# Hiding the steps between the stages of a four-layer graph network: halves, groups of ten blocks and two DMA queues

**Trace summary.** How to read it: one execution, slowest core, us unless ns; L and a number is a source line. 1 busy time by engine, 2 the same in 40 slices (tenths; PEclk the granted TensorE clock), 3 DMA queues, 4 the chain that set the end, 5 groups by cost and what they waited for, 6 DMA issues and landing times.

```text
span 8770.1 us, 257760 instructions
## 1 busy us (share of the span) xinstructions
PE 5988.9 (68%) x98007; PEld 5258.2 (60%) x98008; DVE 4988.7 (57%) x7173; ACT 2154.1 (25%) x5352; POOL 4222.6 (48%) x4193
## 2 busy tenths in 40 slices
PE   2666666666666666666567787882999599767775
PEld 1444445444544454445457777772999599756664
DVE  5777778777877777777769999995000100200001
ACT  1444444434444444344412222220000000000000
POOL 1777777777777777777527777772000000000000
PEclk6777777777777777777769999996999799889998
DMA  7788778887888888878638888885777577599998
GB/s 214 242 263 249 246 242 264 247 246 243 260 250 249 247 252 260 244 245 248 185 132 294 295 294 296 294 296 143 269 255 250 170 259 260 174 182 177 180 175 147
DMA packets 2133107, 2068.82 MB, mean 236 GB/s; under 512 B 1327507, under 2 KB 1761971, under 8 KB 2132355
## 3 DMA queue, kind: packets, MB, share of 16 engines
q1 hardware_dynamic: 1784138, 1461.21, 59.1%
q10 hardware_dynamic: 248592, 443.28, 15.1%
q0 software_dynamic: 100000, 158.60, 5.7%
HBM read 1257.86 MB, written 634.57 MB: 216 GB/s over the span
## 4 chain that ended last, share of the span: by engine, by line
POOL 34%; issue 22%; PE 17%; SPq 11%; DVE 10%; DMA 4%; POOLq 1%; ACT 1%; DVEq 1%; ACTq 0%
POOL recB L1242 32%; PE pG L1849 10%; SPq L2174 9%; PE pT L1849 3%; DVE msum L1580 3%; DVE doh L1401 2%; PE pR L1849 2%; DVE sT L1557 1%; POOLq L1242 1%; DMA srowB<-srD 1%; PE pG L1825 1%; POOL mpl L1260 1%; POOL mpl L1263 1%; PE pT L1801 1%; SPq L2053 1%
## 5 line engine op out<-in xcount | busy, mean ns | idle before, releaser
L1242 POOL DMA_INDIRECT recB<-rec,qpos x3125 | 3175.4, 1016 | 1142.0 <-issue 1141.7
L1746 PE MATMUL pT<-soh,doh 128*128 128x128 bf16 x10600 | 1329.8, 265 | 934.5 <-ACT stg L1953 900.2
L1953 ACT CAST stg<-pT 128x512 fp8e4<-128x512 f32 x2650 | 1490.6, 586 | 976.4 <-PE pT L1746 659.3
L1746 PEld LDWEIGHTS pT<-soh,doh 128*128 128x128 bf16 x10600 | 784.8, 116 | 1028.3 <-ACT stg L1953 1008.7
L1849 PE MATMUL pG<-xw,cl 128*128 128x144 bf16 x13780 | 1048.0, 228 | 289.1 <-DMA cl<-cA 263.8
L1849 PEld LDWEIGHTS pG<-xw,cl 128*128 128x128 fp8e4 x13780 | 911.3, 99 | 290.8 <-issue 290.8
L1825 PE MATMUL pG<-mpl,doh 128*128 128x144 bf16 x10388 | 780.2, 229 | 198.0 <-POOL mpl L1263 190.9
L1401 DVE TENSOR_TENSOR soh<-smd,pG 128x1280 bf16<-128x1280 bf16 x530 | 429.1, 810 | 799.8 <-ACT smd L1935 799.0
L1604 DVE TENSOR_REDUCE ysC<-pG 128x144 f32<-128x432 f32 (+1 forms) x50 | 24.6, 541 | 1468.0 <-PE pG L1849 832.4
L1825 PEld LDWEIGHTS pG<-mpl,doh 128*128 128x128 bf16 x10388 | 680.4, 97 | 248.9 <-POOL mpl L1263 248.7
L1260 POOL TENSOR_TENSOR mpl<-mpl 128x480 f32<-128x480 f32 x530 | 522.9, 987 | 590.1 <-ACT mpl L2018 590.0
(11 more groups left out here) (200 smaller groups left out, 11209.8 us busy)
## 6 DMA issues: line engine op xcount, KB each, us to landing
cl<-cA SPq DMA_DIRECT2D x100, 2880.0 KB, 11.1
recB<-zt ACTq DMA_DIRECT2D x108, 2425.5 KB
brec<-recB SPq DMA_DIRECT2D x477, 495.0 KB
erec<-recB SPq DMA_DIRECT2D x477, 495.0 KB, 4.2
cA<-stg ACTq DMA_DIRECT2D x530, 320.0 KB
srowB<-srD SPq DMA_DIRECT2D x477, 320.0 KB, 4.4
drow<-dlD SPq DMA_DIRECT2D x157, 640.0 KB
rec<-in_edge_attr_dram SPq DMA_DIRECT2D x156, 480.0 KB
```

Of the source, the lines that this page charges most:

```text
L1242: p.indirect_dma_start(recF, bass.IndirectOffsetOnAxis(ap=qpos[:, s, c:c + 1], axis=0), rec[:, s, c, :], None, bounds_check=NK * 128 * NB ...
L1746: ins = t.matmul(B8[6 + (g * 5 + e) % 2][:, h * 256 + b * 128:h * 256 + b * 128 + 128], doh[:, o, 2 * e + b, h * 128:(h + 1) * 128], soh[: ...
L1953: a.copy(stg[:, o, :, e * 256:(e + 1) * 256], B8[6 + (g * 5 + e) % 2][:, :].rearrange("p (h x) -> p h x", h=2), saturate=False).then_inc(e ...
```

**Timings so far.**

| what | before |
| --- | --- |
| measured, median | 8775.48 us |
| profiled execution, its own time | 8772.36 us |
| span of the trace | 8770.1 us |
| PE busy | 5988.9 us (68%) |
| DVE busy | 4988.7 us (57%) |
| DMA, mean | 236 GB/s |
| granted TensorE clock, whole run | 0.821 |
| layer norm and pieces after the first stage (VectorE) | 4467.99 to 4510.6 us |
| second stage | 4512 to 6000 us |
| sums read back before layer three | 6002.31 to 6025.68 us |
| first dense pass | 6158 to 6845 us |
| second dense pass | 6947 to 7628 us |
| transposed pass | 7706 to 8700 us |

**Reference program.**

```python
h = relu(layernorm(x)); x = x + segment_sum(edge_weight * h[dst], src) @ weight + bias
h = relu(layernorm(x)); x = x + (1 + eps) * h + segment_sum(relu(h[src] + edge_attr), dst)
h = relu(layernorm(x)); x = x + A @ (A @ h)      # A: degree-normalised adjacency with self loops
h = relu(layernorm(x)); x = x + B @ h            # B: the same normalisation, edges the other way
```

**Patch.**

- The bias is added earlier, and the product with `weight` runs in 13 steps of up to eight blocks, the steps of group g two groups behind it within the last chunk of the first stage.
- The layer norms after the first and second stages go by halves of 49 blocks; ScalarE does the squares and two of the three pieces.
- The partial sums are read back in halves on two queues before layer three, and in four parts at the end; the result is stored in parts as well.
- The dense passes' per-group result is scaled (pass two: added, normalised), split in pieces and stored group by group; the last group multiplies eight blocks and not ten.
- The 53 windows of `h` are loaded alternately by the SyncE and ScalarE queues, with a semaphore for each of the six units of `cl`; the first three loads of `cl` come before them, and `xq` is loaded by groups.
- The transposed loads begin when the fourth of six units of the last group of pass two has been read.

```diff
+        HALF = [(0, 49), (49, 98)]
+        PART = [(0, 25), (25, 50), (50, 75), (75, 98)]
+        TURN = [(m * 8, min(8, NB - m * 8)) for m in range(13)]
...
+            def centre(k, b, x_, c_):
+                lo, hi = HALF[b]
+                nch(v.tensor_reduce(c_[:, 0, lo:hi], x_[:, lo:hi, :], AX.X, ALU.add))
+                nch(v.tensor_scalar(c_[:, 1, lo:hi], c_[:, 0, lo:hi], 1.0 / D, None, ALU.mult))
+                nch(v.tensor_tensor(qh3[:, lo:hi, :], x_[:, lo:hi, :], bc(c_[:, 1, lo:hi], D), ALU.subtract))
+                nch.mark(f"cen{k}{b}")
+            def scaled(k, o, known, factor):
+                for b, (lo, hi) in enumerate(HALF):
+                    v.wait_ge(t_sq, known + b + 1)
+                    nch(v.tensor_reduce(qst[:, 2, lo:hi], scr[:, lo:hi, :], AX.X, ALU.add))
+                    nch.mark(f"var{k}{b}")
+                for b, (lo, hi) in enumerate(HALF):
+                    v.wait_ge(t_sq, known + b + 3)
+                    nch(v.reciprocal(qst[:, 4, lo:hi], qst[:, 3, lo:hi]))
+                    if factor:
+                        nch(v.tensor_tensor(qst[:, 4, lo:hi], qst[:, 4, lo:hi], qdi[:, lo:hi], ALU.mult))
+                    nch(v.scalar_tensor_tensor(out=qh3[:, lo:hi, :], in0=qh3[:, lo:hi, :], scalar=0.0,
+                                               in1=bc(qst[:, 4, lo:hi], D), op0=ALU.max, op1=ALU.mult))
+                    nch.mark(f"nrm{k}{b}")
+                    nch(v.tensor_tensor(scr[:, lo:hi, :], qh3[:, lo:hi, :], qh_u[:, lo:hi, :], ALU.subtract))
+                    nch.mark(f"res{k}{b}")
+                    nch(v.tensor_tensor(o[:, lo:hi, 2, :], scr[:, lo:hi, :], scr_u[:, lo:hi, :], ALU.subtract))
+                    nch.mark(f"pcs{k}{b}")
...
+            nch(v.tensor_tensor(qx3, qx3, rep(qbi[:, :], NB), ALU.add))
+            def weighted(m):
+                j0, nj = TURN[m]
+                v.wait_ge(t_mm, m + 1)
+                v.tensor_tensor(qx3[:, j0:j0 + nj, :], qx3[:, j0:j0 + nj, :],
+                                B8[3][:, 0:nj * D].rearrange("p (j d) -> p j d", d=D), ALU.add).then_inc(t_ad, 1)
             for b, g in TAIL:
                 columns(b, g)
                 windows(b, g)
+                for m in turned(g - 4) if b == NK - 1 else ():
+                    weighted(m)
             add(NK - 1, JG - 2)
...
+            for g in range(JG - 4, JG):
+                for m in turned(g):
+                    weighted(m)
+            v.wait_ge(t_ad, len(TURN))
+            centre(1, 0, qx3, qst)
...
+            scaled(1, xp, 2, False)
+            nch(v.reciprocal(qdi[:, :], qst[:, 5, :]))
...
-                nch(v.tensor_scalar(qst[:, 5, :], qa3[:, :, D], 1.0, None, ALU.add))
-                nch.mark("agg")
-                nch(v.tensor_tensor(qx3, qx3, rep(qbi[:, :], NB), ALU.add))
-                for c in range(25):
-                    j0, nj = c * 4, min(4, NB - c * 4)
-                    v.wait_ge(t_mm, c + 1)
-                    m = B8[6 + c % 2][:, 0:nj * D].rearrange("p (j d) -> p j d", d=D)
-                    nch(v.tensor_tensor(qx3[:, j0:j0 + nj, :], qx3[:, j0:j0 + nj, :], m, ALU.add))
-                    nch.mark(f"w{c}")
...
                 nch.mark("free")
...
+                for b, (lo, hi) in enumerate(HALF):
+                    v.wait_ge(s_half[b], 32)
+                    nch(v.tensor_tensor(qx3[:, lo:hi, :], qx3[:, lo:hi, :], qh3[:, lo:hi, :], ALU.add))
+                    nch(v.tensor_tensor(qx3[:, lo:hi, :], qx3[:, lo:hi, :], scr[:, lo:hi, :], ALU.add))
+                    centre(2, b, qx3, qst)
+                scaled(2, xpc, 10, True)
+                def gathered(r, J, o, nb):
+                    done = tidied(r, J)
+                    at = bass.ds(J * GB, nb)
+                    v.wait_ge(y_rd, (J + r * JG) * 6 + 6)
+                    for b in range(-(-nb // 3)):
+                        w = min(3, nb - 3 * b)
                         v.tensor_reduce(ysC[:, o, 3 * b:3 * b + w, :],
                                         B8[4 * o + b][:, 0:w * 3 * D].rearrange("p (w k d) -> p w d k", w=w, k=3),
                                         AX.X, ALU.add).then_inc(y_ev, 1)
...
+                    v.wait_ge(y_ev, settled(r, J) + -(-nb // 3))
...
+                    h, di = qh3[:, at, :], qdi[:, at]
+                    then(v.tensor_tensor(h, h, ysC[:, o, 0:nb, :], ALU.add))
+                    then(v.tensor_tensor(h, h, bc(di, D), ALU.mult))
+                    if r == 0:
+                        then(v.tensor_tensor(h, h, bc(di, D), ALU.mult))
+                    else:
+                        x_ = qx3[:, at, :]
+                        c_ = lst[:, :, 0:nb]
+                        then(v.tensor_tensor(x_, x_, h, ALU.add), lambda s, n: hold(v, s, n))
+                        then(v.tensor_reduce(c_[:, 0, :], x_, AX.X, ALU.add))
+                        then(v.tensor_scalar(c_[:, 1, :], c_[:, 0, :], 1.0 / D, None, ALU.mult))
+                        then(v.tensor_tensor(h, x_, bc(c_[:, 1, :], D), ALU.subtract))
+                        then(v.tensor_tensor(sc1[:, 0:nb, :], h, h, ALU.mult))
+                        then(v.tensor_reduce(c_[:, 2, :], sc1[:, 0:nb, :], AX.X, ALU.add))
+                        v.wait_ge(y_sq, J + 1)
+                        then(v.reciprocal(c_[:, 4, :], c_[:, 3, :]))
+                        then(v.tensor_tensor(c_[:, 4, :], c_[:, 4, :], di, ALU.mult))
+                        then(v.scalar_tensor_tensor(out=h, in0=h, scalar=0.0, in1=bc(c_[:, 4, :], D),
+                                                    op0=ALU.max, op1=ALU.mult))
+                    xo = xpc[:, at, :, :]
+                    then(v.tensor_tensor(sc1[:, 0:nb, :], h, qh_u[:, at, :], ALU.subtract))
+                    then(v.tensor_copy(xo[:, :, 0, :], qh_u[:, at, :]))
+                    then(v.tensor_copy(xo[:, :, 1, :], sc1_u[:, 0:nb, :]))
+                    then(v.tensor_tensor(xo[:, :, 2, :], sc1[:, 0:nb, :], sc1_u[:, 0:nb, :], ALU.subtract))
+                    if r == 1:
+                        then(v.tensor_tensor(sc1[:, 0:nb, :], h, bc(di, D), ALU.mult))
+                        then(v.tensor_tensor(x_, x_, sc1[:, 0:nb, :], ALU.add))
...
                 for r in range(2):
...
+                    v.wait_ge(s_ht, (2 + r * JG) * 16)
+                    with v.Fori(0, JG // 2 - 1) as i:
                         for o in range(2):
...
+                            gathered(r, i * 2 + o, o, GB)
+                    gathered(r, JG - 2, 0, GB)
+                    gathered(r, JG - 1, 1, NB - (JG - 1) * GB)
...
-                v.wait_ge(s_nr, 64)
-                nch(v.tensor_tensor(qh3, qh3, nb2[:, :, :], ALU.add))
-                nch(v.tensor_tensor(qh3, qh3, scc[:, :, :], ALU.add))
-                nch(v.tensor_tensor(qh3, qh3, bc(qdi[:, :], D), ALU.mult))
-                nch(v.tensor_tensor(qx3, qx3, qh3, ALU.add))
-                nch.mark("out")
+                for k, (lo, hi) in enumerate(PART):
+                    v.wait_ge(s_np[k], 32)
+                    nch(v.tensor_tensor(scc[:, lo:hi, :], scc[:, lo:hi, :], nb2[:, lo:hi, :], ALU.add))
+                    nch(v.tensor_tensor(scc[:, lo:hi, :], scc[:, lo:hi, :], bc(qdi[:, lo:hi], D), ALU.mult))
+                    nch(v.tensor_tensor(qx3[:, lo:hi, :], qx3[:, lo:hi, :], scc[:, lo:hi, :], ALU.add))
+                    nch.mark(f"out{k}")
...
+            def turn(m):
+                j0, nj = TURN[m]
+                t.wait_ge(e_ad, ((NK - 1) * JG + (j0 + nj - 1) // GB) * 2 + 2)
...
+                else:
+                    t.wait_ge(t_cp, m)
+                for q in range(nj):
+                    ins = t.transpose(B8[q // 4][0:D, q % 4 * 128:(q % 4 + 1) * 128], qa3[:, j0 + q, 0:D], qidf[:, :])
+                ins.then_inc(t_tp, 1)
+            def weigh(m):
+                j0, nj = TURN[m]
+                t.wait_ge(t_cp, m + 1)
+                if m:
+                    t.wait_ge(t_ad, m)
+                for q in range(nj):
+                    ins = t.matmul(B8[3][:, q * D:(q + 1) * D], aT[0:D, m % 2, q // 4, q % 4 * 128:(q % 4 + 1) * 128],
+                                   qw[:, :], start=True, stop=True)
+                ins.then_inc(t_mm, 1)
             for b, g in TAIL:
                 bucket(b, g)
+                for m in turned(g - 2) if b == NK - 1 else ():
+                    if m:
+                        weigh(m - 1)
+                    turn(m)
+            for g in range(JG - 2, JG):
+                for m in turned(g):
+                    weigh(m - 1)
+                    turn(m)
+            weigh(len(TURN) - 1)
             t.wait_ge(e_q, qm["chk"])
...
             with t.Else():
-                t.wait_ge(e_qn, qn["agg"])
-                for c in range(25):
-                    j0, nj = c * 4, min(4, NB - c * 4)
-                    if c >= 2:
-                        t.wait_ge(t_cp, c - 1)
-                    for q in range(nj):
```

(204 more changed lines are left out.)

94 lines of the change are left out of this document (38 added, 56 removed).

**Predicted.** Dense passes stay bound by TensorE, the transposed pass by DMA; the change acts on the gaps between stages. Gains there and in the last groups, together about 365 us, take 8775 to 8408 us, range 8375 to 8450.

**Effect.** The edit saved 4.1% of the run time.

The kernel with the change took 8419.11 us (median of 8 runs, 8408.81 to 8422.16), beside 8776.82 us for the kernel before on the same chip: a ratio of 0.959 (95% interval 0.958 to 0.960), 357.7 us less. The profiled execution spans 8426.4 us.

What follows compares the result with a forecast made beforehand.

Steps and rivals of the forecast that it cites:

- the gap before the first dense pass: Before layer three, 6000 to 6158 us: overlap by halves, a half-hidden store and an earlier TensorE start gain 82 us.
- the one between the passes: Between the dense passes, 102 us become some 20: one group's reduction, scaling and store, and nine windows; 82 us gained.
- the stretch from the second pass's end to the transposed pass's end: Before the transposed pass, 78 us vanish and seven transposed loads are in hand early; 88 us gained.
- the end: At the kernel's end, the 23.62 us of reading, 20 of VectorE and the store overlap in four parts; 22 us gained.
- Starting with the first windows: Before layer three, TensorE starts once the first unit's windows land, not after 53 issues and a cl load; about 48 us.
- The product with the weights: After the first stage, 91 us of product shrink to some 20, while the tail lengthens by an estimated 15 us.
- The layer norm after the first stage: After the first stage, the layer norm drops from 43 us to about 33, since ScalarE takes part of it.
- The last group of eight blocks: Each dense pass's last group saves a fifth of some 68 us, partly lost to uncut cl loads; 20 us for both.
- The transposed pass: Seven transposed loads are in hand before the dense pass ends; the 994 us behind, bound by transposed loads, stay.
- The rival: In the dense passes the granted clock falls from 0.99 to 0.65, adding some 715 us, about 9120 us; chance of slower 0.02.

**Why the prediction was right, and where its terms were off.**

**The outcome.** 8408 us was predicted with a range of 8375 to 8450; it measured 8419 us, 358 less than before. The prediction speaks of about 365 us; its own terms add up to 359 to 364 us, and 8775 less 365 is 8410, slips of a few us. The main cause is that whole-array steps no longer stand alone between the stages: from events in the two traces, the gap before the first dense pass fell from 159 to 79 us, the one between the passes from 103 to 18.5, the stretch from the second pass's end to the transposed pass's end from 1078 to 987, and the end from 66 to 43. That is 279 of 354 us in the traces. The long stages behind them kept their pace, apart from the last group of each dense pass, and the clock: the granted clock was 0.99 of full speed in the dense passes before and after. These four terms had been predicted at 82, 82, 88 and 22 us and came as 80, 85, 90 and 23. The runs undo single parts of the change; the layer norm by halves and the finishing of the sums group by group were not undone alone, so their share is read from the two traces only.

**Starting with the first windows.** Before the first dense pass the prediction gave 25 us to the overlap of read, norm and split, 9 to the halved store and 48 to the start on the first of six units of windows with the count matrices' load ahead of them. The traces show 22, 8 and 50 us (start of the read to start of the last store 81.3 to 59.5 us; the store 18.1 to 9.8; its landing to the first matmul 56.8 to 6.4). With all 53 windows waited for again, and the rest of the change left in, each of the two gaps grew by 19 us and the kernel took 8451 us, not 8419. What the prediction did not separate is the second DMA queue: with all windows issued by one queue the gaps grew by 3 us each and the kernel took 8420 us. TensorE needs some 12 us for a unit of nine windows (nine of 53 in the 68 us of a group), which one queue issues in 8 us (53 in 47 us), so after the first unit the second queue has nothing to shorten. The rest of the 50 us, some 30, goes with the second queue and the early load of the count matrices (10.4 us, the last thing waited for before the change) together; no run undid that load alone. The Trainium skill, page DMA: Bandwidth & Descriptors, section Issuing engines are not separate DMA queues, says that starting DMAs from several engines saves only the time to initiate them. The 3 us for each gap agree with that.

**The product with the weights: the step that was mis-sized.** The prediction left some 20 us of the product behind the last groups of the first stage and 15 more among them, and so gave a gain of about 56 us from the last scatter to the layer norm. It was 41 (147 to 106 us). Two things were missed. First, the product is bound by TensorE's own FP32 time, which the interleaving doesn't remove: in the changed kernel its matmuls and transposes still keep TensorE busy for 35.7 + 20.0 = 56 us in that stretch. The last groups grew from 53 to 74 us, by some 20 and not 15, and five steps of 6.6 us, not three, were left when they ran out. With the steps all put behind the groups the stretch took 129 us, so interleaving hides 23 us and no more (15 in the medians, 8434 against 8419 us); with BF16 operands for the product alone it took 70 us, and the kernel 8365. For eight blocks at a granted clock of half the full speed the product took 3.65 us in FP32 and 0.50 in BF16. The Trainium skill, page FP8 and Floating Point Precision, section TensorE Precision Notes, states that a true FP32 matmul makes four passes through the array. The trace doesn't show passes: it has two FP32 records for each block where BF16 has one, and seven times the time, not four.

Second, the prediction had no term for the clock among the last groups. Leaving out the first 18 us, which were near the lower level in the three traces with the change (0.53 or 0.54), the granted clock was 0.78 of full speed with FP32 steps among the groups, 0.89 with the steps put behind them (0.89 in the kernel before as well, 4339 to 4374 us), and 1.00 with the BF16 product. The two levels are 1.2 and 2.4 GHz; the same eight transposes took 1.84 us at the lower one and 0.99 at the upper, the product of eight blocks in FP32 3.65 and 1.91 us. Why the FP32 steps go with more time at the lower level is not settled by these runs.

**The layer norm after the first stage.** Predicted to shrink from 43 us to 33, it took 36 (4437.5 to 4473.5): VectorE is busy for 34 of the 38 us around it, one half's operations behind the other's; the second stage was 4 us longer in this trace, so that 2.5 us of the 10 arrived.

**The last group of eight blocks.** The prediction booked 20 us for both passes, reasoning that the loads of the count matrices, which weren't cut, would hold the shorter group. They did not: with ten blocks put back the passes grew by 12 and 19 us and the kernel by 30, to 8449 us. The passes had gained 32 us, so this one edit is nearly all of it, and TensorE, busy for 657 of 671 us, sets their pace to the end. This term was 12 us too low, where the product's was 15 and the layer norm's 7.5 us too high: that the whole came out within 11 us is in part luck of opposite errors.

**The transposed pass.** The prediction counted the early start of its loads, with seven buffers filled before the dense pass ends, at some 10 of the 88 us. With the loads held back to the pass's end, the stretch was 8 us longer in the trace, and the kernel took 8420 us: the times can tell that neither from no difference nor from 8 us. The rest of the 90 us is the layer norm, the store and the reload, which now run group by group within the dense pass; that share is read from the traces (VectorE 100 us busy within the pass, before 23), and no run undid the group-wise finish alone.

**The rival.** A granted clock that falls once the idle gaps are gone did not appear: 0.99 in both dense passes and 0.96 in the transposed one, before 0.95.

**What to carry to other kernels.**

- A step over the whole array between two stages is best cut along the stages' own groups: store each group when it is done, and wait for each unit of the next stage's operands by itself. Here the wait by unit was worth 32 us, the second queue nothing measurable; look at how long one unit feeds the consumer against how long one queue takes to issue the next.
- Before moving work into another stage's idle time, add up the moved work's own busy time on each engine, at the clock of that stretch. An idle half of TensorE for 50 us can't take in 56 us of FP32 work; cutting its precision, where the result can bear that, was worth more (54 us) than its place (15).
- A wasted fifth of the last group is worth its full share when the stage is bound by the engine that does it.

**What was not expected of the hardware.**

- The granted clock in the first stage's tail, from 18 us behind its last scatter on, was 0.78 with interleaved FP32 products (55 us), 0.89 without any (30 us), and 1.00 with BF16 ones (36 us).
- TensorE stopped for about 3 us at some places of the dense passes' loop with nothing to wait for by the profile (four times, 13.6 us, in the first pass of the changed kernel; six times, 16.2 us, before); in the kernel with the BF16 product the first pass had none of these stops, only 5.6 us of waits for VectorE, and was 10 us shorter, though its dense code is the same.
